# Dividing VectorE's lumps and joining the local products with the values in an attention and expert kernel

## The diff under test

Three things change. The statistics, the apply and the choice of VectorE are each cut into two parts that stand in neighbouring steps or on either side of a step's maximum. The local products take pairs in groups of 2, 2, 2 and 1 in each half of a unit, so the step of a group is that of its last pair plus 2 (plus 3 for the first group of a half). The buffers of exponentials go from 4 to 8.

```diff
-PROBS = 4
+PROBS = 8
...
+LOCAL_GROUPS = (2, 2, 2, 1)
...
+def grouped(halves, pairs, sizes):
+    return [tuple(range(pairs * half + sum(sizes[:i]), pairs * half + sum(sizes[:i + 1]))) for half in range(halves) for i in range(len(sizes))]
...
     if kind == LOCAL:
-        return [(k,) for k in range(14)]
+        return grouped(2, 7, LOCAL_GROUPS)
...
-MOMENTS = {LOCAL: 11, CAUSAL: 9}
-ROOT = {LOCAL: 12, CAUSAL: 10}
-APPLY = {LOCAL: 5, CAUSAL: 12}
+STATS = {LOCAL: (9, 10), CAUSAL: (8, 9)}
+MOMENTS = {LOCAL: 12, CAUSAL: 9}
+ROOT = {LOCAL: 13, CAUSAL: 10}
+APPLY = {LOCAL: (5, 6), CAUSAL: (12, 12)}
 ADD_RESIDUAL = 14
+CHOOSE = 17
...
+                    if real(w) and layer(w) == CAUSAL and k == STATS[CAUSAL][1]:
+                        tile_stats(w, 1)
+                    if real(w) and layer(w) == CAUSAL and k == APPLY[CAUSAL][0]:
+                        apply(w, 0)
+                    if real(w) and layer(w) == CAUSAL and k == CHOOSE:
+                        find_choices(w)
                     for u, m in MAXIMA.get((it, k), ()):
                         maximum(u, m)
                     if project_at(it, k - 1) is not None:
                         low_part(project_at(it, k - 1))
+                    if real(w) and k == STATS[layer(w)][0]:
+                        tile_stats(w, 0)
+                    if real(w) and layer(w) == LOCAL and k == STATS[LOCAL][1]:
+                        tile_stats(w, 1)
                     if real(w) and k == MOMENTS[layer(w)]:
                         moments(w)
                         variances(w)
-                    if real(w - 1) and layer(w - 1) == LOCAL and k == APPLY[LOCAL]:
-                        apply(w - 1)
-                    if real(w) and layer(w) == CAUSAL and k == APPLY[CAUSAL]:
-                        apply(w)
+                    if real(w - 1) and layer(w - 1) == LOCAL and k in APPLY[LOCAL]:
+                        apply(w - 1, APPLY[LOCAL].index(k))
+                    if real(w) and layer(w) == CAUSAL and k == APPLY[CAUSAL][1]:
+                        apply(w, 1)
                     if "logits" in before:
                         top_two(before["logits"])
-                    if real(w) and layer(w) == CAUSAL and k == 17:
-                        choose(w)
+                    if real(w) and layer(w) == CAUSAL and k == CHOOSE:
+                        mark_choices(w)
...
-                                            probs[:, slot, r * T + col:r * T + col + width], start=(within == 0), stop=False,
-                                            skip_group_check=True)
+                                            probs[:, slot, r * T + col:r * T + col + width], start=(within == 0 and c not in begun),
+                                            stop=False, skip_group_check=True)
+                    begun.add(c)
```

More of the change, by code:

```diff
@@ L1004, in add_input, with tile_stats, moments @@
                     nc.vector.tensor_tensor(y[:, :, :], proj, resid[:, b, :, :], ALU.add).then_inc(misc_taken, 1)
-            def moments(w):
+            def tile_stats(w, half):
                 dve.wait_ge(misc_taken, JOB["out", w])
-                for t in range(NT):
+                for t in range(2 * half, 2 * half + 2):
                     last = nc.vector.bn_stats(stats[:, t, :], y[:, t, :])
                 last.then_inc(stats_done, 1)
-                dve.wait_ge(stats_done, w + 1)
+            def moments(w):
+                dve.wait_ge(stats_done, 2 * w + 2)
                 for t in range(NT):
@@ L1024, in variances, with apply @@
                 nc.vector.tensor_scalar(var_eps[:, 0, :], mean_var[:, :, 1], EPS, None, ALU.add).then_inc(var_done, 1)
-            def apply(w):
+            def apply(w, half):
                 dve.wait_ge(rstd_done, w + 1)
+                own = range(2 * half, 2 * half + 2)
                 if layer(w) == LOCAL:
-                    nc.vector.tensor_tensor(h_part[:, :], var_eps[:, 0, :], rstd[:, 0, :], ALU.mult).then_inc(h_part_done, 1)
-                    for t in range(NT):
+                    if half == 0:
+                        nc.vector.tensor_tensor(h_part[:, :], var_eps[:, 0, :], rstd[:, 0, :], ALU.mult).then_inc(h_part_done, 1)
+                    for t in own:
                         nc.vector.tensor_scalar(resid[:, w, t, :], y[:, t, :], mean_var[:, t, 0:1], rstd[:, 0, t:t + 1],
                                                 ALU.subtract, ALU.mult)
-                    dve.wait_ge(h_part_done, w + 1)
-                    nc.vector.tensor_tensor(h_scale[:, w, :], h_part[:, :], rstd[:, 1, :], ALU.mult).then_inc(x1_ready, 1)
+                    if half:
+                        dve.wait_ge(h_part_done, w + 1)
+                        nc.vector.tensor_tensor(h_scale[:, w, :], h_part[:, :], rstd[:, 1, :], ALU.mult).then_inc(x1_ready, 1)
                 else:
                     b = w - B
-                    if b:
+                    if b and half == 0:
                         dve.wait_ge(misc_filled, JOB["xf", w - 1])
@@ L1041, in apply @@
                         dve.wait_ge(rows_copied, b)
-                    for t in range(NT):
+                    for t in own:
                         last = nc.vector.tensor_scalar(rows[:, 0, t, 0:C], y[:, t, :], mean_var[:, t, 0:1], rstd[:, 0, t:t + 1],
                                                        ALU.subtract, ALU.mult)
-                    last.then_inc(applied, 1)
+                    if half:
+                        last.then_inc(applied, 1)
             def take_logits(w):
@@ L1059, in top_two, with find_choices @@
                 last.then_inc(routed, 1)
-            def choose(w):
+            def find_choices(w):
                 b = w - B
@@ L1070, in choose, with mark_choices @@
                 nc.vector.tensor_tensor(gap[:, :], top_val[:, :, 1], top_val[:, :, 0], ALU.subtract).then_inc(routed, 1)
+            def mark_choices(w):
+                b = w - B
+                done = {name: b * len(ROUTE) + (i + 1) for i, name in enumerate(ROUTE)}
                 dve.wait_ge(routed, done["idx"])
@@ L1345, in _ @@
                 if m == CHAIN["moments"]:
+                    tile_stats(LAST, 0)
+                    tile_stats(LAST, 1)
                     moments(LAST)
@@ L1349, in _ @@
                 if m == CHAIN["apply"]:
-                    apply(LAST)
+                    apply(LAST, 0)
+                    apply(LAST, 1)
                 if m == CHAIN["logits"]:
@@ L1354, in _ @@
                 if m == CHAIN["choose"]:
-                    choose(LAST)
+                    find_choices(LAST)
+                    mark_choices(LAST)
                 if m == CHAIN["place"]:
@@ L1498, in times_v @@
                               key=lambda piece: (piece[1], piece[0] // 2))
+                begun = set()
                 for gs, j, q0, width, col, r, slot in work:
```

## What the kernel has to compute

```python
x = L0_attn_x                                   # (8, 512, 128) f32
# local layer: 16 heads of 8, key j allowed for query i where i - 128 <= j <= i
x = layernorm(x + local_attention(x, w_qkv, w_out))
# causal layer, pre-norm, then 8 experts, each token goes to its best 2
h = layernorm(x) * ln1_g + ln1_b
x_resid = x + causal_attention(h, w_qkv, w_o)
xf = layernorm(x_resid) * ln2_g + ln2_b
top_w, top_i = top_k(softmax(xf @ w_gate), 2);  top_w /= top_w.sum(-1)
y = x_resid + sum_e gate_e * (gelu(xf @ w1[e] + b1[e]) @ w2[e] + b2[e])
x = layernorm(x + y)
```

## Where the time went without the edit

| | |
|---|---|
| time, median of 3 runs (lowest to highest) | 761.12 us (758.25 to 761.34) |
| the profiled execution: its time, its span | 764.54 us, 762.8 us |
| granted TensorE clock, mean, share of full | 0.938 |
| busy: TensorE, VectorE, ScalarE, GpSimd | 629.2, 565.9, 463.2, 420.3 us |
| chain that ended last: TensorE, VectorE, DMA, issue, ScalarE | 45%, 15%, 12%, 10%, 7% |
| products with the values (L1502) on that chain | 9%, the largest line |

### One profiled run, no edit

How to read it: one execution, slowest core, us unless ns; L and a number is a source line. 1 busy time by engine, 2 the same in 40 slices (tenths; PEclk the granted TensorE clock), 3 DMA queues, 4 the chain that set the end, 5 groups by cost and what they waited for, 6 DMA issues and landing times.

```text
span 762.8 us, 20439 instructions
## 1 busy us (share of the span) xinstructions
PE 629.2 (82%) x7679; PEld 385.0 (50%) x7679; DVE 565.9 (74%) x1265; ACT 463.2 (61%) x774; POOL 420.3 (55%) x646
## 2 busy tenths in 40 slices
PE   3578988999988798889888988888777996899960
PEld 1433544544544443444443444344326996899960
DVE  2565677888877889898898889888634775566666
ACT  3045676766775576767676767667764573466534
POOL 5026566667666453344646464657756545555663
PEclk8567999999999999999999999999978999999995
DMA  6745645744642608162717171720221223222655
GB/s 194 190 118 104 170 125 99 179 138 97 164 134 51 181 26 199 42 160 63 179 50 193 54 188 49 194 56 22 65 68 36 71 64 85 68 68 72 124 116 165
DMA packets 59004, 84.31 MB, mean 111 GB/s; under 512 B 7848, under 2 KB 48272, under 8 KB 55836
## 3 DMA queue, kind: packets, MB, share of 16 engines
q1 hardware_dynamic: 52284, 68.78, 35.9%
q0 software_dynamic: 6336, 13.71, 7.6%
q10 hardware_dynamic: 288, 0.52, 0.2%
HBM read 43.55 MB, written 37.17 MB: 106 GB/s over the span
## 4 chain that ended last, share of the span: by engine, by line
PE 45%; DVE 15%; DMA 12%; issue 10%; ACT 7%; POOL 5%; SPq 3%; another core or an unknown queue 1%; POOLq 0%; DVEq 0%; ACTq 0%
PE side_ps L1502 9%; PE pair_ps L1651 8%; PE pair_ps L1663 8%; DMA arena<-parts_dram 7%; PE pair_ps L1425 4%; ACT probs L762 4%; DVE row_max L938 4%; PE pair_ps L1523 4%; POOL rows_dram L672 2%; DVE row_max L940 2%; SPq L489 2%; DMA rows_dram<-rows,row_at 2%; PE pair_ps L1482 2%; PE pair_ps L1476 2%; ACT parts L801 1%
## 5 line engine op out<-in xcount | busy, mean ns | idle before, releaser
L762 ACT ACTIVATE probs<-pair_ps 128x1024 f32<-128x1024 f32 x272 | 275.9, 1022 | 126.9 <-PE pair_ps L1425 122.2
L1502 PE MATMUL side_ps<-probs,v_aug 128*32 128x256 f32 (+3 forms) x2048 | 163.1, 414 | 9.1 <-POOL probs L660 4.1
L889 ACT ACTIVATE arena<-pair_ps,arena 128x128 f32<-128x128 f32 x284 | 80.9, 370 | 78.1 <-PE pair_ps L1651 54.3
L647 POOL TENSOR_SCALAR_AFFINE_SELECT probs<-probs 128x512 f32<-128x512 f32 x96 | 61.4, 640 | 116.8 <-ACT probs L762 115.9
L1425 PE MATMUL pair_ps<-arena 50*128 50x256 bf16 (+3 forms) x1024 | 108.0, 287 | 18.4 <-DVE row_max L938 6.3
L929 DVE TENSOR_REDUCE row_max<-pair_ps 128x4 f32<-128x768 f32 x96 | 89.1, 950 | 29.3 <-PE pair_ps L1459 28.7
L713 POOL DMA_INDIRECT outputs_dram<-arena x71 | 71.1, 1001 | 65.9 <-DVE arena L1293 37.5
L1651 PE MATMUL pair_ps<-arena 128*128 128x128 f32 x568 | 78.6, 283 | 16.0 <-issue 7.9
L938 DVE TENSOR_REDUCE row_max<-pair_ps 128x2 f32<-128x1024 f32 x64 | 76.6, 1219 | 9.1 <-PE pair_ps L1482 7.4
L1425 PEld LDWEIGHTS pair_ps<-arena 50*128 50x128 bf16 x1024 | 32.4, 95 | 99.7 <-issue 47.8
L1651 PEld LDWEIGHTS pair_ps<-arena 128*128 128x128 f32 x568 | 71.5, 197 | 18.3 <-issue 16.7
(11 more groups left out here) (178 smaller groups left out, 1009.8 us busy)
## 6 DMA issues: line engine op xcount, KB each, us to landing
arena<-parts_dram SPq DMA_DIRECT2D x96, 192.0 KB
parts_dram<-parts SPq DMA_DIRECT2D x32, 384.0 KB
parts_dram<-parts SPq DMA_DIRECT2D x32, 256.0 KB
pack<-in_pack SPq DMA_DIRECT2D x8, 578.0 KB
arena<-rows_dram SPq DMA_DIRECT2D x71, 65.0 KB
parts_dram<-parts SPq DMA_DIRECT2D x32, 128.0 KB
arena<-parts_dram SPq DMA_DIRECT2D x32, 128.0 KB
resid<-outputs_dram POOLq DMA_DIRECT2D x6, 512.0 KB
```

Source lines behind the costliest of these rows:

```text
L762: nc.scalar.activation(probs[:, n % PROBS, :], pair_ps[RING_AT["score", n][0]][:, :, :].rearrange("p b t -> p (b t)"), ACT.Exp, scale=SCAL ...
L889: last = nc.scalar.activation(hidden[n % H_DEPTH][:, f * BLK:(f + 1) * BLK], hidden_ps[n % 2][:, f * BLK:(f + 1) * BLK], ACT.Gelu_apprx_ta ...
L1502: last = nc.tensor.matmul(o_ps[c * VHEAD:(c + 1) * VHEAD, q0:q0 + width], v_aug[u % 2][:, j, first:first + VHEAD], probs[:, slot, r * T + ...
```

## On the chip

The kernel now needs 1.7% more time.

| | before | after |
|---|---|---|
| time, median of 10 runs each (lowest to highest) | 760.52 us (755.11 to 763.49) | 773.03 us (767.3 to 781.88) |
| ratio | | 1.0166, 95% interval 1.0125 to 1.0207 |
| span of the profiled execution | 762.8 us | 773.7 us |
| busy TensorE, VectorE | 629.2, 565.9 us | 629.6, 567.8 us |

The account below looks back on a forecast made before the run. The prediction took the chain to run mostly on TensorE, with waits for buffers that readers release. 761.1 + 3 (eight local units) + 2 (seven causal units) gave about 766 us; it predicted 765.5 us, range 757 to 774.

Parts of the forecast that it names:

- The joins' saving: Local unit: four joins put two products of 0.57 us into one of 1.02, saving 0.48 us.
- The empty steps: Local unit: steps 6, 9, 10, 13 without product, three more, each losing about 0.36 us, 1.08 us; net +0.4 a unit.
- VectorE's local parts: VectorE's divided work in local units: the prediction gave it no cost.
- The causal apply: Causal step 12: first half waits for rows' DMA ahead of a 1.21 us maximum, up to +1.2 us; seven units +2 net.
- The gain in the gaps: Causal unit: half of the statistics (0.86 us) may fall into an earlier VectorE gap, gaining 0.4 us.
- Dividing the choice: VectorE's choice split in two: moves nothing in sum.

## Review

### Why the prediction was right in direction and low in size

**What bounds the time.** The forecast took TensorE's waits for the rotating PSUM buffers as the bound in the attention units. That held: TensorE's busy time over the kernel hardly changed (629.2 and 629.6 us), while the time rose by 12.5 us, from 760.52 to 773.03. The forecast was 765.5 us; the measured time lies one microsecond inside the upper end of its range of 757 to 774.

**The main cause.** Joining the local products two by two, with the eight buffers that this needs and nothing else changed, took 770.42 us against 761.1, a ratio of 1.0117 (1.0029 to 1.0205); dividing VectorE's work alone took 763.52 us, 1.0072 (1.0025 to 1.0120). The intervals overlap, but the local units say the same: a steady one grows from 26.58 to 27.47 us by the joins alone, to 27.10 us by VectorE's parts alone, and to 28.07 us by both. So the joins are the larger part of the measured 1.0166. In such a unit they save 0.56 us of TensorE's work and add 1.45 us of idle time. A single product of 0.57 us in a step had covered time in which the next PSUM buffer was still being read; a step with none leaves it open, and a double step wins back only 0.14 us a join. The eight buffers were not run alone; with them, single products and exponentials of half the columns the kernel took 758.34 us against 759.23, so nothing points to a cost of theirs.

**The joins' saving.** Forecast 0.48 us a unit, measured 0.56: right.

**The empty steps.** Forecast: three more steps of a local unit without a product, each losing 0.36 us to a wait for the exponential, 1.08 us in all, and after the joins' saving and a part hidden a net of 0.4 us a unit, 3 us in all. The net was mis-sized: it was 0.89 us. The count was one short. Behind the three counted steps the new waits came near the forecast: 0.55 us behind step 6, 0.15 and 0.32 us behind step 10, and 0.16 us more for the shift's DMA, after step 13: 1.18 us. The fourth is step 3, where the turn of the outputs lost the product ahead of it and waited 0.47 us for a maximum. All these together, 1.65 us, are a little more than the 1.45 us of added idle time. Nor were all these waits for the exponential: with exponentials of half the columns, joined products still took 764.19 us against 758.34 with single ones, the waits then being for VectorE. And it was not the place of these steps: with the first products of each half back in their old steps, so that as many steps are empty but others, the kernel took 770.26 us, and the waits of 0.47, 0.15 and 0.32 us gave way to 0.65 us for VectorE's division and 0.49 us for its split of the shift. How the loss divides among the steps is read from these waits; no run filled them one by one.

**VectorE's local parts.** The forecast counted them as nothing. This step failed: the two halves of the statistics went from behind the split of the shift to ahead of it, and the shift (made from the row maxima, sent through TensorE, ScalarE and a DMA) decides when the next unit's scores begin. Put back behind it, with the rest of the change in place, the unit went from 28.07 to 27.48 us; VectorE's parts alone made it 27.10 instead of 26.58. That is 0.5 to 0.6 us a unit.

**The causal apply.** Forecast: its first half, moved ahead of a maximum of 1.21 us, starts to wait for the rows' DMA that much earlier and holds the maximum, up to 1.2 us a unit, 2 us in all. The wait and the hold came as forecast: VectorE's waits for that DMA went from 1.0 to 8.0 us in total. What the forecast lacked is the clock. With the apply in one piece behind the maximum, three units took 37.8, 37.0 and 38.2 us instead of 40.7, 40.6 and 40.7, and the kernel 768.78 us. In the long ones TensorE stopped for 1.9 to 2.2 us, and behind each stop its granted clock was 0.50 for some three microseconds. Against the units of the kernel with the apply in one piece, the early half cost 0.8 to 1.4 us a unit where the clock did not fall, about the forecast's 1.2, and 2.1 to 3.6 us where it fell (six units each, in three kernels, one profile of each). Over the causal units of the whole change the sum came near the forecast all the same (3.2 us in one profile each). That nearness is luck: the gains that follow were larger than forecast as well.

**The gain in the gaps.** Forecast 0.4 us a causal unit from half of the statistics in an earlier gap. The first causal unit, which has no rows' DMA to wait for, became shorter by 0.86 us with the whole change, and the same with the apply in one piece or with the local statistics late, so the divided statistics or choice gain there, and more than forecast. The 0.64 us that the stretch ahead of it gained are not of this kind: they went when the local statistics were put back. Dividing the choice was forecast to move nothing; it was not taken apart from the statistics, and is left open.

### What to carry to other kernels

Where an engine goes round a few buffers that others read, a small piece of work in every step is cover for the readers; joining two pieces is worth only what the joint saves, and can lay bare a wait in the step that it empties. Which steps a regrouping empties is best counted from the table, as one that is overlooked can bring a wait of its own. Before a lump is divided, look at what now stands ahead of what: a part that goes in front of a hand-over delays it (here 0.96 us of statistics ahead of the shift cost 0.59 us a unit), and a part that carries a wait for a DMA should not go ahead of work that another engine needs. Shortening the reader that the trace names may only bring the next one forward, so test that before it is called the cause.

### What the hardware showed

A stop of TensorE cost more than its own length. With 0.18 us of work in 2 us, its granted clock went from 1.00 to 0.50 soon after it had begun again, though it was then busy, and a product that takes 1.07 us at full clock took 1.93. The Trainium skill's page "TensorE: Matmul & The Clock Gate", in the section "Part 1: The HAM clock gate", names two states of that clock, 1.2 and 2.4 GHz, set by how busy TensorE has recently been. The trace agrees on the two levels: the stretches inside the fall show 0.50 and those outside 1.00, and values between stand only at its edges (0.70). A stop of the same length need not end the same way: with VectorE's parts alone TensorE stopped twice for 1.81 us, and the clock fell behind one of them only.
